# A new instruction order on all engines of a one-core audio-tower kernel, with two PSUM banks reassigned

**Profiler page.** The page is one execution under the profiler, slowest core; times in us unless marked ns, Lnnn a source line. Parts: engine busy times, 40 slices in busy tenths (PEclk is TensorE's granted clock), DMA queues, the critical chain, the costliest instruction groups (busy, mean ns, idle before and its releaser), DMA issues. The chain is left out here.

```text
span 857.6 us, 11579 instructions
## 1 busy us (share of the span) xinstructions
PE 759.4 (89%) x3785; PEld 614.1 (72%) x3785; DVE 480.8 (56%) x1709; ACT 337.3 (39%) x577; POOL 276.0 (32%) x393
## 2 busy tenths in 40 slices
PE   4389898999899999999999999999989998887826
PEld 2267677887787788787878788778877887765614
DVE  5245435354496535955594348764775376275270
ACT  1122324543355415444544425633563346233211
POOL 2213334441543224332533143424342344220100
PEclk9996899998999869999999679999999999677555
DMA  5010240210011002010201002000200010010100
GB/s 174 25 35 17 67 133 4 87 31 4 28 57 34 0 1 78 14 34 1 71 20 34 0 21 71 22 14 7 75 15 12 19 39 1 7 50 1 50 6 7
DMA packets 26860, 29.25 MB, mean 34 GB/s; under 512 B 7936, under 2 KB 20656, under 8 KB 26544
## 3 DMA queue, kind: packets, MB, share of 16 engines
q1 hardware_dynamic: 26800, 28.51, 11.1%
HBM read 16.57 MB, written 3.28 MB: 23 GB/s over the span
## 5 line engine op out<-in xcount | busy, mean ns | idle before, releaser
L348 PE MATMUL pA<-h,wch 128*128 128x512 f32 x640 | 217.7, 422 | 4.4 <-POOL h L1394 4.4
L348 PEld LDWEIGHTS pA<-h,wch 128*128 128x128 f32 x640 | 122.5, 197 | 38.1 <-issue 8.5
L348 PE MATMUL pA<-h,wcl 128*128 128x512 f32 x320 | 130.5, 408 | 0.0
L742 ACT ACTIVATE h<-pZ 128x512 fp32r<-128x512 f32 x128 | 74.8, 597 | 135.6 <-PE pZ L348 135.2
L1078 DVE SCALAR_TENSOR_TENSOR h<-pZ,h 128x512 fp32r<-128x512 f32 x128 | 86.0, 686 | 70.1 <-ACT h L742 68.9
L1390 POOL TENSOR_TENSOR rstd<-vare,cst 128x4 f32<-128x4 f32 (+1 forms) x64 | 62.4, 976 | 170.1 <-DVE vare L1085 170.1
L348 PE MATMUL pZ<-xst,w0s 101*128 101x512 f32 x128 | 66.2, 543 | 24.9 <-DVE h L1078 12.7
L348 PEld LDWEIGHTS pA<-h,wcl 128*128 128x128 f32 x320 | 62.7, 196 | 15.7
L742 ACT ACTIVATE y<-y,vec 128x512 f32<-128x512 f32 (+1 forms) x64 | 50.1, 785 | 58.7 <-DVE y L1090 58.7
L1394 POOL TENSOR_SCALAR h<-y 128x512 fp32r<-128x512 f32 x48 | 32.1, 669 | 114.5 <-ACT y L742 98.5
L1418 POOL TENSOR_TENSOR h<-y,h 128x512 fp32r<-128x512 f32 x48 | 60.3, 1263 | 1.5
(11 more groups left out here) (176 smaller groups left out, 1326.9 us busy)
## 6 DMA issues: line engine op xcount, KB each, us to landing
wr<-sums SPq DMA_DIRECT2D x64, 128.0 KB, 2.0
xst<-xh SPq DMA_DIRECT2D x64, 66.0 KB
xt<-in_x SPq DMA_DIRECT2D x16, 176.0 KB
xst<-xl SPq DMA_DIRECT2D x32, 66.0 KB
wr<-in_wr SPq DMA_DIRECT2D x2, 1024.0 KB, 5.6
sums<-wr SPq DMA_DIRECT2D x2, 1024.0 KB, 4.9
xst<-xh SPq DMA_DIRECT2D x32, 44.0 KB
g<-in_wconv SPq DMA_DIRECT2D x1, 1024.0 KB, 8.7
```

What stands on the lines that cost most here:

```text
L348: return nc.tensor.matmul(out, lhs, rhs, start=start, stop=stop)
L742: return nc.scalar.activation(out, in_, func, **k)
```

**Timings so far.**

| What | Value |
|---|---|
| median of 3 runs | 862.43 us |
| the profiled execution's own time | 859.45 us |
| its span | 857.6 us |
| TensorE busy (matmuls) | 759.4 us, 89% |
| VectorE busy | 480.8 us, 56% |
| ScalarE busy | 337.3 us, 39% |
| GpSimd busy | 276.0 us, 32% |
| mean granted TensorE clock | 0.887 of full |

**Task.**

```python
h = relu(cnorm(conv(x, conv0_w, stride=5)))      # 1 -> 128 channels, 2048 steps
h = relu(cnorm(conv(h, conv1_w, stride=4)))      # 512 steps
h = relu(cnorm(conv(h, conv2_w, stride=2)))      # 256 steps
h = relu(cnorm(conv(h, conv3_w, stride=2)))      # 128 steps
f = transpose(h)                                 # per signal: 128 steps x 128 channels
imp = sigmoid(gelu(gelu(f @ w1 + b1) @ w2 + b2) @ w3 + b3) + TEMP   # 128 -> 512 -> 512 -> 1
imp = imp / imp.sum() * 64
cs = cumsum(imp)                                 # -> pooling weights wmat (128 x 64)
h = relu(cnorm(wmat.T @ f))                      # 64 columns x 128 channels
h = h + softmax(s * (s >= top_half(s))) @ v @ W_out + b_out   # attention on layernorm(h)
h = h + ffn(layernorm(h))                        # Wi, two layers (shared + routed expert), Wo
```

**Modification.** The bank of conv3's accumulation becomes the second conv1 bank, and the bank of f's transposes the second MLP bank. The loops over `body(i)` with absent groups left out are replaced on all engines by an opening, a body for i from 2 to 5, and a closing that is written out. Inside the body each engine's instructions stand in another order, and the body begins at another point of the period. Waits that TensorE makes ahead of some products are written out as constants or as multiples of the group's number. The helpers that issue the work are as before.

```diff
@@ -198,7 +198,7 @@
         pZ, pM, pT = [ps("pZ0"), ps("pZ1")], [ps("pM0"), ps("pM1")], ps("pT")
         pF = pZ[1]
         var_bank = {1: pV, 2: pV, 3: pM[0], 4: pM[1]}
-        pC3, pFT = pM[0], pT
+        pC3, pFT = pA[1], pM[1]
 
 
         s_const, s_wcload, s_small = sem("const_loaded"), sem("conv_weights_loaded"), sem("small_weights_loaded")
...
@@ PE: the new steady body, for i in 2..5 (before: for i in -1..11) @@
             def body(i):
+                ga, gb, gc, gd, ge, gf, gg = (i - s for s in range(-1, 6))
+                pe.wait_ge(s_h0l, 16 * gd + 16)
+                var0(gc, 0)
+                if 0 <= gf < NG:
+                    scores(gf)
+                conv1(gd, 1, 0, range(0, 4))
+                if 0 <= gf < NG:
+                    pe.wait_ge(s_s, gf + 1)
+                    values(gf)
+                spread0(gc, 0)
+                conv1(gd, 1, 0, range(4, 8))
+                if 0 <= ge < NG:
+                    mlp1(ge, 0)
+                pe.wait_ge(s_xs, 2 * gc + 1)
+                quad_form(gc, 1)
+                conv1(gd, 1, 1, range(0, 4))
+                if 0 <= ge < NG:
+                    mlp1(ge, 1)
+                if 0 <= ge < NG:
+                    pe.wait_ge(s_g1, 4 * ge + 1)
                     mlp1(ge, 2)
+                conv1(gd, 1, 1, range(4, 8))
+                conv0(gc, 0, 0)
+                if 0 <= ge < NG:
+                    pe.wait_ge(s_g1, 4 * ge + 2)
                     mlp1(ge, 3)
+                var(1, 4 * gd + 3)
+                pe.wait_ge(s_quadx, 2 * gc + 2)
+                conv0(gc, 0, 1)
+                conv2(gd, 0)
+                pe.wait_ge(s_h0l, 16 * gc + 1)
+                conv0(gc, 0, 2)
+                pe.wait_ge(ns[1]["eps"], 4 * gd + 3)
+                var(1, 4 * gd + 4, 1)
+                pe.wait_ge(s_h0l, 16 * gc + 2)
+                conv0(gc, 0, 3)
+                if 0 <= ge < NG:
                     mlp2(ge, 0)
+                pe.wait_ge(ns[1]["eps"], 4 * gd + 4)
+                spread(1, 4 * gd + 3)
+                if 0 <= ge < NG:
                     mlp2(ge, 1)
+                pe.wait_ge(s_h0l, 16 * gc + 4)
+                var0(gc, 1)
+                if 0 <= gf < NG:
+                    e_transposes(gf)
+                pe.wait_ge(ns[1]["z"], 4 * gd + 3)
+                spread(1, 4 * gd + 4, 1)
+                conv0(gc, 0, 4)
+                if 0 <= gf < NG:
+                    attend(gf)
+                if 0 <= ge < NG:
+                    if i <= 3:
+                        pe.wait_ge(s_g2, 4 * ge + 1)
                     mlp2(ge, 2)
+                pe.wait_ge(s_eps0, 2 * gc + 2)
+                conv0(gc, 0, 5)
+                pe.wait_ge(ns[1]["z"], 4 * gd + 4)
+                var(2, 2 * gd + 1)
+                if 0 <= ge < NG:
+                    pe.wait_ge(s_g2, 4 * ge + 2)
                     mlp2(ge, 3)
+                pe.wait_ge(s_h0l, 16 * gc + 6)
+                spread0(gc, 1)
+                conv0(gc, 0, 6)
+                if 0 <= gf < NG:
+                    x2_transposes(gf)
+                spread(2, 2 * gd + 1)
+                pe.wait_ge(s_xs, 2 * gc + 2)
+                conv0(gc, 0, 7)
+                if 0 <= ge < NG:
+                    pe.wait_ge(s_g2, 4 * ge + 4)
+                    f_transposes(ge)
+                if 0 <= gf < NG:
+                    ffn_in(gf)
+                if 0 <= ge < NG:
                     mlp3(ge)
+                conv2(gd, 1)
+                if 0 <= gf < NG:
+                    ffn_layer(gf, 0)
+                pe.wait_ge(s_h0l, 16 * gc + 8)
+                quad_form(gb, 0)
+                if 0 <= ge < NG:
                     total(ge)
+                pe.wait_ge(ns[2]["sq"], 2 * gd + 2)
+                conv1(gc, 0, 0, range(0, 4))
+                conv0(gc, 1, 0)
+                var(2, 2 * gd + 2)
+                if 0 <= ge < NG:
                     cumsum(ge)
+                conv1(gc, 0, 0, range(4, 8))
+                if 0 <= gf < NG:
+                    ffn_layer(gf, 1)
+                if 0 <= ge < NG:
                     shares(ge)
+                spread(2, 2 * gd + 2)
+                if 0 <= ge < NG:
                     pool(ge)
+                conv1(gc, 0, 1, range(0, 4))
+                if 0 <= ge < NG:
                     var(4, ge + 1, blocks=2)
+                if i <= 2:
+                    pe.wait_ge(s_quadx, 2 * gb + 1)
+                conv0(gc, 1, 1)
+                if 0 <= gf < NG:
+                    ffn_out(gf)
+                conv1(gc, 0, 1, range(4, 8))
+                pe.wait_ge(s_h0l, 16 * gc + 9)
+                conv0(gc, 1, 2)
+                if 0 <= ge < NG:
                     spread(4, ge + 1, blocks=2)
+                if i <= 2:
+                    pe.wait_ge(s_h0l, 16 * gc + 10)
+                conv0(gc, 1, 3)
+                var(1, 4 * gc + 1)
+                pe.wait_ge(ns[1]["sq"], 4 * gc + 2)
+                conv3(gd)
+                pe.wait_ge(ns[1]["eps"], 4 * gc + 1)
+                var(1, 4 * gc + 2, 1)
+                pe.wait_ge(s_h0l, 16 * gc + 11)
+                conv0(gc, 1, 4)
+                pe.wait_ge(s_h0l, 16 * gc + 12)
+                conv0(gc, 1, 5)
+                pe.wait_ge(ns[1]["eps"], 4 * gc + 2)
+                spread(1, 4 * gc + 1)
+                if 0 <= ge < NG:
                     x_transposes(ge)
+                var(3, gd + 1)
+                pe.wait_ge(s_h0l, 16 * gc + 13)
+                conv0(gc, 1, 6)
+                pe.wait_ge(s_h0l, 16 * gc + 14)
+                conv0(gc, 1, 7)
+                if 0 <= ge < NG:
                     queries(ge)
+                pe.wait_ge(ns[1]["z"], 4 * gc + 1)
+                spread(1, 4 * gc + 2, 1)
+                spread(3, gd + 1)
...
+            def closing():
...
+                conv1(7, 1, 1, range(4, 8))
+                pe.wait_ge(s_g1, 26)
+                mlp1(6, 3)
+                var(1, 31)
+                conv2(7, 0)
+                pe.wait_ge(ns[1]["eps"], 31)
+                var(1, 32, 1)
+                mlp2(6, 0)
+                pe.wait_ge(ns[1]["eps"], 32)
+                spread(1, 31)
+                mlp2(6, 1)
+                e_transposes(5)
+                pe.wait_ge(ns[1]["z"], 31)
+                spread(1, 32, 1)
+                attend(5)
+                mlp2(6, 2)
+                pe.wait_ge(ns[1]["z"], 32)
+                var(2, 15)
+                pe.wait_ge(s_g2, 26)
+                mlp2(6, 3)
+                x2_transposes(5)
+                spread(2, 15)
+                pe.wait_ge(s_g2, 28)
+                f_transposes(6)
+                ffn_in(5)
+                mlp3(6)
+                conv2(7, 1)
+                ffn_layer(5, 0)
+                total(6)
+                var(2, 16)
+                cumsum(6)
+                ffn_layer(5, 1)
+                shares(6)
+                spread(2, 16)
+                pool(6)
+                var(4, 7, blocks=2)
+                ffn_out(5)
+                spread(4, 7, blocks=2)
+                conv3(7)
+                x_transposes(6)
+                var(3, 8)
+                queries(6)
+                spread(3, 8)
+                scores(6)
+                pe.wait_ge(s_s, 7)
+                values(6)
+                mlp1(7, 0)
+                mlp1(7, 1)
+                pe.wait_ge(s_g1, 29)
+                mlp1(7, 2)
+                pe.wait_ge(s_g1, 30)
+                mlp1(7, 3)
+                mlp2(7, 0)
+                mlp2(7, 1)
+                e_transposes(6)
+                attend(6)
+                mlp2(7, 2)
+                pe.wait_ge(s_g2, 30)
+                mlp2(7, 3)
+                x2_transposes(6)
+                pe.wait_ge(s_g2, 32)
+                f_transposes(7)
+                ffn_in(6)
+                mlp3(7)
+                ffn_layer(6, 0)
+                total(7)
+                cumsum(7)
+                ffn_layer(6, 1)
+                shares(7)
+                pool(7)
+                var(4, 8, blocks=2)
+                ffn_out(6)
+                spread(4, 8, blocks=2)
+                x_transposes(7)
+                queries(7)
+                scores(7)
+                pe.wait_ge(s_s, 8)
+                values(7)
+                e_transposes(7)
+                attend(7)
+                x2_transposes(7)
+                ffn_in(7)
+                ffn_layer(7, 0)
+                ffn_layer(7, 1)
+                ffn_out(7)
...
@@ DVE: new steady body, its part around the attention @@
+                norm(1, 4 * gd + 2, 1)
+                if 0 <= ge < NG:
+                    norm(3, ge + 1)
+                root0(gc, 0)
+                spread_0(gc, 0)
+                if 0 <= gf < NG:
+                    topk(gf, 0)
+                scale_x(gc, 0)
+                if 0 <= gf < NG:
+                    topk(gf, 1)
+                if 0 <= gf < NG:
+                    topk(gf, 2)
+                if 0 <= gf < NG:
```

(353 more changed lines are left out.)

1481 lines of the change are left out of this document (1028 added, 453 removed).

**Predicted.** TensorE was taken to bound the middle; 862.4 less 8 (middle), plus 4 (tail), less 1 (values product) gave 857.4 us. The prediction was 857.5 us, range 843 to 873.

**Effect.** New time over old: 0.9652, so faster.

The kernel after took 830.94 us, the median of 4 runs (828.03 to 834.35), against 862.34 us for the kernel before in the same comparison: a ratio of 0.9652, with a 95% interval of 0.9578 to 0.9727. Ratios and intervals leave out single executions in which the chip ran in a slower state, so a ratio can differ a little from the quotient of two medians.

The account below looks back on a forecast made before the run.

Parts of the forecast that it names:

- What bounds the middle: Middle of the kernel: TensorE bounds it, its matmuls following each other nearly without a gap, with small waits.
- The waits it can win: Middle: only 16.5 us of TensorE waits (shares 7.2, conv0 7.1, conv1 2.2) can be won; gain about 8 us.
- the waits for the shares and for conv0's evictions: Middle, TensorE: most of the 7.2 us for differenced shares and half of conv0's 7.1 us would go.
- Conv3 in a conv1 bank: Middle: conv3 waits for that bank's squares behind one small product, costing perhaps 1 to 2 us over the groups.
- The tail: Last two groups: TensorE waits for top-k before the last 24 mlp2 products of group 7; charged 4 us.
- its own 6: Tail: the last 24 mlp2 products, about 6 us of work done later, partly inside waits TensorE had anyway.
- group 7's values product: Tail: it no longer waits 3.93 us for group 6's result, but top-k sets the end; gains 1 us at most.
- The other side: Slower conv0 evictions, 1 to 2 us a group, plus the tail's full 6: about 870 us; chance of slower 0.33.

**Why the prediction was wrong.**

**The main cause of the measured 31.4 us.** TensorE's matmuls lost far less time to its half clock. Between the first importance sums of group 0 and of group 5, where both kernels do the same work, TensorE's busy time fell by 23.9 us (437.91 to 414.01) and its mean granted clock rose from 0.93 to 0.98. In the old kernel TensorE waited 1.15 us in each period for the differenced shares, next to a stretch of small products, and in every second period it then ran for two stretches of about 10 and 14 us at half clock. The change takes this wait away and breaks the stretch with conv1 blocks. With the wait alone removed from the old kernel, by a few small VectorE ops put ahead of two evictions, with TensorE's order and the banks unchanged, it took 833.05 us against 859.61 (ratio 0.9678, 0.9593 to 0.9763; the whole change has 0.9652, 0.9578 to 0.9727), and its clock there was 0.98 as well. That the new kernel's clock has the same cause is the nearest reading; no run put the old 1.15 us wait back into it.

**What bounds the middle: right.** The prediction said that TensorE bounds it. Its work and the clock set the period.

**The waits it can win: right in size, wrong as a bound.** It said that the middle can win only the 16.5 us of its three largest waits, and put the gain at 8 us. The waits there fell from 15.3 to 7.4 us, by 7.9. That the size agrees is partly luck: the waits for the shares and for conv0's evictions fell by 11.0 us there instead of about 10, three more waits of 2.8 us together went too, and 5.9 us that were not forecast came in (TensorE's waits for VectorE's `xs` rose from 0.9 to 3.5 us, those for the DMA into `xst` from nothing to 3.3). But the middle got 32.8 us shorter. The failed step is "in the middle it can win only these 16.5 us": it took the busy time of TensorE as fixed because no product was added or removed. That busy time held about 31 us lost to half clock, and the page before shows it, as dips in the clock's slices in the middle of a part 90% busy or more. 23.9 us of busy time and 8.9 us of idle time make up the 32.8. The Trainium skill, on its page "TensorE: Matmul & The Clock Gate" (A second HAM failure mode: psum-queue depth-cycling), tells of short idle times between groups of matmuls that make the clock swing between its two levels. The traces agree in part: the kernel before swung, with periods of 86.69 us at full clock and 97.86 us at 0.86, and with its 1.15 us gaps gone the clock rose from 0.93 to 0.98, but in that run one stretch of about 10 us at half clock came with no wait in the 30 us before it.

**Conv3 in a conv1 bank: not on the path.** It was charged 1 to 2 us. With the two banks reassigned in the old order the kernel took 867.26 us, a ratio of 1.0061 (0.9986 to 1.0135), and its middle 454.00 us for 454.25. In the new kernel no wait ahead of conv3 is seen in the middle.

**The tail: right in direction, too small.** The prediction charged 4 us less 1, from the scores of group 6 on. From there to the end both kernels do nearly the same work (the new order has eight small products fewer there), and it grew by 5.1 us (104.0 to 109.1). TensorE's timeline there, first a row of the kernel before (the importance sum of group 7), then the kernel after:

```profile
780.65 1.81 PE L348 MATMUL pM<-cst,g2sum 128*128 128x1 f32 x8
...
717.15 1.92 PE L374 MATMUL pT<-lxt,qT 65*128 65x128 f32 x8
...
739.55 0.66 PE L537 MATMUL pT<-cst,swork 128*128 128x128 f32 x4 [2.52 <-ACT swork L1182]
...
742.11 0.77 PE L374 MATMUL pM<-g1h,m2h 128*128 128x512 f32 x1
...
749.11 0.60 PE L550 MATMUL pT<-cst,l2x 128*64 128x128 f32 x4
...
751.69 1.05 PE L374 MATMUL pM<-cst,g2sum 128*128 128x1 f32 x8
...
773.57 1.06 PE L514 MATMUL pT<-cst,lx 128*64 128x128 f32 x4 [4.90 <-DVE lx L1842]
...
780.73 1.97 PE L374 MATMUL pT<-wvo,lxt 65*128 65x64 f32 x8 [0.69 <-ACT s L1182]
```

From the scores of group 6 to the importance sum of group 7 it takes 34.5 us, where before it took 27.1 (753.59 to 780.65). The top-k chain itself is as long as it was, 22.4 us from the scores to the transposes of its result for 22.9; but the last 24 products of mlp2 now stand behind it and take 7.0 us there (742.11 to 749.11). So the order acts as was said, and the term was mis-sized: 7.5 us where it put 4, after a discount from its own 6 for which it gave no row. TensorE's busy time makes up 4.9 of the 7.5 us, at a clock of 0.79 for 0.88. The next stretch, up to the transposes for the scores of group 7, gives 2.1 us back (23.95 to 21.88). The wait of group 7's values product for a result (3.93 us) is gone, with 0.69 us for another releaser in its place, and the end came 52.7 us after those transposes for 53.0 us: the forecast of at most 1 us held.

**The other side.** The prediction's way to a slower kernel was slower evictions of conv0 in the tighter order, with a block of top-k on VectorE. It did not come: between 120 and 720 us the conv0 products waited 0.6 us for evictions where they had waited 7.1. It is real, though: with the small products moved back into one run beside conv0 the new kernel took 870.34 us, and its waits in the middle rose from 7.4 to 17.7 us, those for evictions of conv0 from 0.6 to 3.7.

**What stays open.** The old kernel had the same 1.15 us wait in every period and had the long half-clock stretches only in every second. No run shows why. A long half-clock stretch also came without a gap. Nor was a gap of over 1 us made regularly between large blocks; gaps of 0.67 us there, put into the new kernel, cost no clock (836.2 us, and a clock of 0.99 in the middle). With the shares product moved behind the next eight sums and one conv0 product in the old kernel, which also removes the wait, it took 845.5 us and one of the two long half-clock stretches stayed in each such period, so where the small products stand still matters. Which share of the new kernel's gain comes from the missing wait and which from the broken run, and whether the new order needs the new banks, was not told apart.

**What to carry to other kernels.**

A matmul-bound stretch can win more than its waits: compare the period's length and granted clock from one period to the next before taking busy time as fixed. When a short wait of TensorE stands beside a run of small products, first look at what the releasing engine did just ahead of the op that was awaited; here a few small ops moved on VectorE (833.05 us) was worth nearly as much as a new order on every engine (830.94 us). The order of the steady part should be looked at by itself in the tail, where nothing is left to cover a chain that is awaited too early.

**What the runs showed of the hardware.**

A VectorE op of 0.25 us took 1.3 us beside a GpSimd op on 128x512 elements. The timeline before, of VectorE and then of GpSimd:

```profile
287.84 0.15 DVE L1148 COPY cums<-pM 128x4 f32<-128x4 f32 x1
288.03 2.18 DVE L1150 TENSOR_SCALAR over<-cst,cums 128x65 f32<-128x65 f32 x4
290.25 0.42 DVE L1152 TENSOR_TENSOR diff<-over 128x256 f32<-128x256 f32 x1
...
288.69 1.31 POOL L1418 TENSOR_TENSOR h<-y,h 128x512 fp32r<-128x512 f32 x1
```

Four such ops took 2.18 us before and 0.74 in the kernel after, where no GpSimd op on 128x512 elements ran beside them; a GpSimd op on 128x4 (`rstd`) did in seven of eight groups, and held nothing. The longest of all 32 such ops took 1315 ns before and 258 after, with medians of 249 and 248. With these ops put ahead of the two evictions in the old kernel the longest took 257 ns. So 1.4 us of the awaited chain was this hold, and 1.29 the two evictions ahead of it. The Trainium skill's page "GPSIMD Engine Reference" (Specifications) says that GpSimd shares its SBUF interfaces with VectorE. The trace agrees with that, as far as these rows go, though no run isolated it.

The fall of the clock cost more than the idle time next to it by far: with 5.4 us of waits gone, TensorE's busy time in the middle fell by 20.7 us. The granted clock fell to 0.5 in stretches of which the first began about 1.6 us behind the wait (290.73 to 292.4 us), while TensorE's busy time, by the profile, was unbroken.
